# Idle products on a zero tile, setup loads in one queue, and another order of stages

### Which function is being tuned?

```python
x = L0_attn_x                                   # (8, 256, 128), one sequence per core
xn = _layernorm(x)
x = x + block_A(xn) + cell_B(xn)                # block_A: 16-head attention with relative positions, Wo, norm, W1, W2, norm
                                                # cell_B, below: a chain of six 8-head attentions
...
for c in range(6):                              # cell_B
    q = ew[c, 0] * (nodes[in_q] @ We[eq] + be[eq])          # in_q = c - 1
    k = ew[c, 1] * (nodes[in_k] @ We[ek] + be[ek])
    v = ew[c, 2] * (nodes[in_v] @ We[ev] + be[ev])
    nodes[c] = act_w[c] * _mha(q, k, v, Wq[c], Wk[c], Wv[c], Wo[c]) + q
...
xn = _layernorm(x)
x = x + state_space_block(xn) + experts(xn)     # a selective scan of 16 states with a feed-forward behind it; 8 experts, top 2
```

### What does the change do?

The bfloat16 identity and its load are gone; idle products read the zero tile, and `prep_t` waits for the normed input alone. All setup loads are issued by SyncE in one queue: input, first cut of the first pack (now laid out as identity, columns, then weights), the rest of that pack, the weights of block_A, then the other packs. `warm` has 32 products in place of 22. Idle products may now also stand ahead of `bcdt`, `state`, `spread_c` and `expert`; the new list gives none to these. The list has another order of stages, 77 idle products in place of 74 (53 in place of 50 ahead of `z_t`, 4 new ones ahead of `inproj`, none any more ahead of the first `max` of three attentions), and some results are in other banks of PSUM.

```diff
 SCHEDULE = """
-prep_root prep_stats prep_apply warm fold_q.0 prep_t fold_v.0 fold_k.0 a_write v.0 pads k.0 fold_k.1 aproj q.0 fold_v.1 bias.0 max.B.0+2 max.B.1
+prep_stats prep_apply warm fold_q.0 prep_t fold_v.0 fold_k.0 v.0 k.0 fold_k.1 q.0 prep_root fold_v.1 aproj top.B.0 a_write max.B.0 max.B.1 bias.0
...
-out.B.5 end_y ctx.5+1 node.5 n0_root z_t+50 end_apply inproj expert.0 end_x n0_stats xc n1_apply conv dt_fold.1 expert.1 silu.0 bc bcdt soft expert.2
-expert.3 dtx w_down.5 expert.4 state.0 scan.0 state.1 decay.0 spread_c.0 expert.5 state.2 decay.1 expert.6 mix.0 spread_c.1 state.3 expert.7
+end_apply ctx.5 node.5+2 z_t+53 end_x n0_stats n1_apply inproj+4 xc expert.0 expert.1 conv dt_fold.1 bc n0_root bcdt silu.0 soft expert.2 dtx expert.3
+expert.4 state.0 spread_c.0 state.1 decay.0 expert.5 state.2 scan.0 decay.1 expert.6 spread_c.1 state.3 mix.0 expert.7 spread_c.2 scan.1 decay.2
...
-        ident = first_pack[:, PACK:PACK + P]
+        FIRST_AT = t["b_first"].shape[1] - PACK
+        FIRST_CUT = FIRST_AT + PACK_AT["we_k"]
+        ident = first_pack[:, 0:P]
...
-        ident_bf = sb("ident_bf", [P, P], BF16)
...
-            sp.dma_start(first_pack[:, FIRST_CUT:PACK], t["b_first"][:, FIRST_CUT:PACK]).then_inc(s_rest, 16)
+            sp.dma_start(first_pack[:, 0:FIRST_CUT], t["b_first"][:, 0:FIRST_CUT]).then_inc(s_first, 16)
+            sp.dma_start(first_pack[:, FIRST_CUT:], t["b_first"][:, FIRST_CUT:]).then_inc(s_rest, 16)
+            sp.dma_start(waq[:, :, :], t["a_w"]).then_inc(s_load_a, 16)
             sp.dma_start(packs[1], t["b_pack"][:, 0, :]).then_inc(s_pack[0], 16)
-            sp.dma_start(waq[:, :, :], t["a_w"]).then_inc(s_load_a, 16)
...
-            warm = ident_bf[:, :].unsqueeze(1).to_broadcast([P, 2, P])
+            warm = idle[:, :].unsqueeze(1).to_broadcast([P, 2, P])
 
             def busy(o, *stage):
                 for _ in range(BUSY[stage]):
-                    pe.matmul(o[:, 0:2 * P], ident_bf[:, :], warm, start=True, stop=True)
+                    pe.matmul(o[:, 0:2 * P], idle[:, :], warm, start=True, stop=True)
...
             def prep_t(b):
-                pe.wait_ge(s_bf16, 16 * N_BF16)
                 pe.wait_ge(*norm_steps["prep"].at(b, APPLIED))
...
             def expert(b, i):
                 e, k = i // 2, i % 2
+                o = take(b, ("h", i))
+                busy(o, "expert", i)
                 pe.wait_ge(*zme_done.at(b, 1))
                 if k == 0:
                     pe.wait_ge(up_in[e], 16)
-                o = take(b, ("h", i))
...
-            act.dma_start(first_pack[:, PACK:], t["b_first"][:, PACK:]).then_inc(s_first, 16)
-            act.dma_start(first_pack[:, 0:FIRST_CUT], t["b_first"][:, 0:FIRST_CUT]).then_inc(s_first, 16)
-            act.dma_start(ident_bf[:, :].bitcast(U16), t["ident_bf"]).then_inc(s_bf16, 16)
...
-N_FIRST, N_BF16 = 2, 1
-WARM_UP = 22
-FIRST_CUT = PACK_AT["we_k"]
+N_FIRST = 1
+WARM_UP = 32
```

More of the change, by code:

```diff
@@ L78 @@
 SCHEDULE = """
-prep_root prep_stats prep_apply warm fold_q.0 prep_t fold_v.0 fold_k.0 a_write v.0 pads k.0 fold_k.1 aproj q.0 fold_v.1 bias.0 max.B.0+2 max.B.1
-top.B.0 bias.1 k.1 max.B.2 scaled.0 w_down.0 top.B.1 rows.B.0 rows.B.1 top.B.2 scaled.1 fold_v.2 max.B.3 w_up.0 score.B.0 top.B.3 t_rows.0 fold_q.1
-bias.2 exp.B.0 rows.B.2 rows.B.3 v_read fold_q.2 exp.B.1 t_rows.1 score.B.1 score.B.2 exp.B.2 fold_q.3 exp.B.3 fold_k.2 table score.B.3 fold_v.3
-out.B.0 values.B.0.0 values.B.0.1 fold_k.3 post_b.0+1 fold_q.4 fold_v.4 ctx.0 node.0 fold_k.4 bias.3 a_stack top.B.4 q.1 top.B.5 v.1 bias.4 top.B.6
@@ L83 @@
[L83 to L94, removed]
@@ L95 @@
-top.B.20 max.B.21 ab_t v.5 max.B.22 ff_root rows.B.20 w_up.3 max.B.23 top.B.21 rows.B.21 rows.B.22 exp.B.20 att top.B.22 score.B.20 score.B.21
-top.B.23 w_up.4 end_root w_up.5 exp.B.21 ff_y rows.B.23 score.B.22 score.B.23 values.B.5.0 values.B.5.1 post_b.5 exp.B.22 exp.B.23 ff_apply dt_fold.0
-out.B.5 end_y ctx.5+1 node.5 n0_root z_t+50 end_apply inproj expert.0 end_x n0_stats xc n1_apply conv dt_fold.1 expert.1 silu.0 bc bcdt soft expert.2
-expert.3 dtx w_down.5 expert.4 state.0 scan.0 state.1 decay.0 spread_c.0 expert.5 state.2 decay.1 expert.6 mix.0 spread_c.1 state.3 expert.7
@@ L99 @@
[L99 to L102, removed]
@@ L103 @@
-n2_root h_t+2 expert_y.5 ffn.0 expert_y.6 ffn.1 expert_y.7 ffn_out store total
+prep_stats prep_apply warm fold_q.0 prep_t fold_v.0 fold_k.0 v.0 k.0 fold_k.1 q.0 prep_root fold_v.1 aproj top.B.0 a_write max.B.0 max.B.1 bias.0
+top.B.1 k.1 max.B.2 scaled.0 top.B.2 bias.1 rows.B.0 w_down.0 t_rows.0 rows.B.1 fold_v.2 max.B.3 top.B.3 score.B.0 exp.B.0 pads fold_q.1 rows.B.2
+fold_q.2 exp.B.1 rows.B.3 score.B.1 exp.B.2 score.B.2 fold_k.2 fold_q.3 exp.B.3 t_rows.1 table score.B.3 a_stack v_read fold_v.3 out.B.0 values.B.0.0
@@ new lines @@
+values.B.0.1 bias.2 fold_k.3 post_b.0 fold_q.4 scaled.1 fold_v.4 ctx.0 node.0 fold_k.4 q.1+2 bias.3 top.B.4 top.B.5 t_rows.2 late.0 v.1 top.B.6
+max.B.4 max.B.5 k.2 max.B.6 rows.B.4 rows.B.5 max.B.7 score.B.4 late.1 exp.B.4 rows.B.6 rows.B.7+2 score.B.5 top.B.7 score.B.6 exp.B.5 exp.B.6
+values_a fold_k.5 score.B.7+1 max.A.0 scaled.2 top.A.0 values.B.1.0 values.B.1.1 max.A.1 w_up.0 post_b.1 top.A.1 max.A.2 exp.B.7 out.B.1 ctx.1 top.A.2
+node.1 max.A.3 top.A.3 q.2 v.2 rows.A.0 top.B.8 max.B.8 w_up.1 max.B.9 fold_q.5 top.B.9 top.B.10 t_rows.3 scaled.3 k.3 max.B.10 rows.B.8 rows.B.9
@@ new lines @@
+max.B.11 top.B.11 score.B.8 exp.B.8 rows.A.1 rows.B.10+5 rows.B.11 exp.B.9 exp.B.10 exp.B.11 score.B.9 score.B.10 fold_v.5 rows.A.2 out.B.2 rows.A.3
+top.A.4 bias.4 score.B.11 max.A.4 w_down.1 late.2 values.B.2.0 values.B.2.1 exp.A.0 score.A.0 pos.0 post_b.2 top.A.5 max.A.5 ctx.2 node.2+1 exp.A.1
+score.A.1 q.3 k.4 top.B.12 top.B.13 out.A.0 max.B.12 max.B.13 values.A.0.0 max.B.14 top.B.14 top.B.15 exp.A.2 top.A.6 max.B.15 rows.B.12 pos.1
+rows.B.13 v.3 w_down.2 consts score.A.2 exp.A.3 post_a.0 max.A.6 pos.2 score.A.3 rows.B.14 w_up.2 rows.B.15+4 exp.B.12 exp.B.13 rows.A.4 add.0
@@ new lines @@
+score.B.12 score.B.13 out.A.1 values.A.1.0 top.A.7 scaled.4 score.B.14 score.B.15 post_a.1 max.A.7 rows.A.5 values.B.3.0 exp.B.14 exp.B.15 out.B.3
+values.B.3.1 pos.3 rows.A.6 o_write rows.A.7 post_b.3 score.A.4 exp.A.4 score.A.5 bias.5 ctx.3 exp.A.5 bias_end node.3 exp.A.6 score.A.6 score.A.7
+exp.A.7 q.4 values.A.2.0 max.B.16 top.B.16 out.A.2 scaled.5 xn_bo values.A.3.0 out.A.3 rows.B.16 post_a.2 post_a.3 wo_root o_read top.B.17 score.B.16
+max.B.17 exp.B.16 top.B.18 v.4 gather max.B.18 top.B.19 max.B.19 rows.B.17 w12 rows.B.18 score.B.17 exp.B.17 rows.B.19 bias_ff score.B.18 score.B.19
@@ new lines @@
+values.B.4.0 w_up.3 exp.B.18 values.B.4.1 post_b.4+2 exp.B.19 out.B.4 wo_y ctx.4+1 node.4 k.5 q.5 ab_t ff_root wo_apply w_down.3 w_up.4 top.B.20
+max.B.20 att max.B.21 v.5 max.B.22 top.B.21 top.B.22 rows.B.20 max.B.23 rows.B.21 w_up.5 rows.B.22 score.B.20 exp.B.20 top.B.23 exp.B.21 score.B.21
+rows.B.23 score.B.22 ff_y exp.B.22 score.B.23 dt_fold.0 exp.B.23 values.B.5.0 values.B.5.1 post_b.5 ff_apply w_down.4 end_root out.B.5 w_down.5 end_y
+end_apply ctx.5 node.5+2 z_t+53 end_x n0_stats n1_apply inproj+4 xc expert.0 expert.1 conv dt_fold.1 bc n0_root bcdt silu.0 soft expert.2 dtx expert.3
@@ new lines @@
+expert.4 state.0 spread_c.0 state.1 decay.0 expert.5 state.2 scan.0 decay.1 expert.6 spread_c.1 state.3 mix.0 expert.7 spread_c.2 scan.1 decay.2
+w_up.6 router mix.1 scan.2 expert.8 decay.3 rank expert.9 skip mix.2 sum.0 add.1 silu.1 state.4 scan.3 expert_y.0 sum.1 spread_c.3 decay.4 mix.3 add.2
+state.5 add.3 decay.5 w_up.7 scan.4 add.4 sum.2 expert.10 spread_c.4 expert.11 state.6 expert.12 scan.5 expert.13 w_down.6 state.7 mix.4 mix.5 sum.3
+decay.6 spread_c.5 scan.6 w_down.7 expert.14 sum.4 mix.6 scan.7 decay.7 add.5 mix.7 expert.15 spread_c.6 sum.5 silu.2 spread_c.7 sum.6 n0_apply silu.3
@@ L104 @@
+expert_y.1 silu.4 y silu.5 silu.6 sum.7 expert_y.2 add.6 silu.7 x2 n2_root n2_stats n2_apply expert_y.3 expert_y.4 h_t expert_y.5 ffn.0 expert_y.6
+ffn.1 expert_y.7 ffn_out add.7 total store
 """.split()
 BANKS = (
-    "0120120120121212121021021021021020201201202020210210212120120120120101012012012020210345672013720172017017217107127121"
-    "727272172172107210721"
+    "0120120120202020202102102102102121201201212121021021020201201201201212121021021010210345672013720172012012172702712712"
+    "727272172721702170217"
@@ L160, in hybrid_layers @@
         first_pack = sb("first_pack", [P, t["b_first"].shape[1]])
-        ident = first_pack[:, PACK:PACK + P]
+        FIRST_AT = t["b_first"].shape[1] - PACK
+        FIRST_CUT = FIRST_AT + PACK_AT["we_k"]
+        ident = first_pack[:, 0:P]
         sel = sb("sel", [3 * 32, 32], BF16)
         idle = sb("idle", [P, P], BF16)
-        ident_bf = sb("ident_bf", [P, P], BF16)
         lower = sb("lower", [P, EX, EX])
         half_neg = sb("half_neg", [P, 2])
-        ewb = first_pack[:, PACK + P:PACK + P + 4 * NODES]
-        cols = first_pack[:, PACK + P + 4 * NODES:]
```

(16 more changed lines are left out.)

### Where does the old version spend its time?

One profiled execution on the slowest core, in us unless ns is written; L12 is line 12 of the kernel. 1 busy time (PEld: TensorE's weight loads), 2 busy tenths in 40 slices (PEclk: granted clock), 3 DMA queues, 4 the chain that ended last, 5 costly groups with the idle time before them and its releaser, 6 DMA issues.

```text
span 232.0 us, 4359 instructions; the slowest of 8 cores (227.4 to 232.0 us)
## 1 busy us (share of the span) xinstructions
PE 213.6 (92%) x1668; PEld 153.5 (66%) x1668; DVE 115.4 (50%) x227; ACT 119.1 (51%) x211; POOL 50.4 (22%) x62
## 2 busy tenths in 40 slices
PE   7299999999999999899998999989895999999994
PEld 5298776867667666556565666658682676675994
DVE  1113822372664436525045148235338899997622
ACT  2024554356237552674825543710599699798050
POOL 6894000000500000000000020123003954960400
PEclk9659997999999999999999999988999579999999
DMA  6995901449637751000003000053000004001000
GB/s 105 286 333 180 134 3 20 46 88 174 59 82 189 214 191 62 0 3 0 3 0 48 0 0 3 1 157 118 0 0 0 4 0 136 0 0 48 0 3 23
DMA packets 25908, 15.73 MB, mean 68 GB/s; under 512 B 18288, under 2 KB 22272, under 8 KB 25888
## 3 DMA queue, kind: packets, MB, share of 16 engines
q1 hardware_dynamic: 25456, 15.12, 27.1%
q10 hardware_dynamic: 432, 0.33, 0.6%
HBM read 14.27 MB, written 1.18 MB: 67 GB/s over the span
## 4 chain that ended last, share of the span: by engine, by line
PE 81%; ACT 6%; DVE 5%; DMA 4%; issue 2%; ACTq 0%
PE strips L794 11%; PE strips L823 10%; PE attn_out L837 7%; PE ps L1042 5%; PE ps L810 5%; PE ps L986 5%; DMA ident_bf<-in_ident_bf 4%; PE strips L625 3%; DVE row_max_B L1370 3%; PE ps L1055 3%; PE attn_out L1055 3%; PE ps L729 3%; PE ps L861 2%; PE ps L740 2%; PE attn_out L843 1%
## 5 line engine op out<-in xcount | busy, mean ns | idle before, releaser
L1141 ACT ACTIVATE probs<-strips 128x1024 f32<-128x1024 f32 x32 | 32.0, 1022 | 21.3 <-PE strips L823 19.4
L1370 DVE TENSOR_REDUCE row_max_B<-strips 128x4 f32<-128x1024 f32 x24 | 28.9, 1222 | 23.8 <-PE strips L794 23.6
L823 PE MATMUL strips<-q_heads_b,k_heads_b 32*128 32x256 f32 x192 | 22.7, 399 | 0.2 <-DVE row_max_A L1370 0.2
L794 PE MATMUL strips<-k_heads_b,q_heads_b 32*128 32x256 f32 x192 | 21.1, 399 | 1.0 <-DVE row_max_B L1370 0.6
L1370 DVE TENSOR_REDUCE row_max_A<-strips 128x4 f32<-128x1024 f32 x8 | 9.7, 1223 | 17.4 <-PE strips L794 17.4
L823 PEld LDWEIGHTS strips<-q_heads_b,k_heads_b 32*128 32x128 f32 x192 | 14.7, 184 | 4.0 <-issue 1.7
L794 PEld LDWEIGHTS strips<-k_heads_b,q_heads_b 32*128 32x128 f32 x192 | 13.3, 184 | 5.7 <-issue 2.5
L1699 POOL TENSOR_TENSOR hb<-nt,wmk 128x1024 f32<-128x1024 f32 x5 | 11.7, 2353 | 23.1 <-DVE wmk L1494 16.6
L1657 POOL TENSOR_TENSOR rstd_wo<-veps_wo,half_neg 128x2 f32<-128x2 f32 x1 | 0.7, 727 | 72.0 <-DVE veps_wo L1339 72.0
L1133 ACT ACTIVATE q_heads_b<-ps,bias_q 64x256 f32<-64x256 f32 x24 | 11.2, 468 | 8.1 <-PE ps L810 7.7
L1516 DVE TENSOR_TENSOR_SCAN hb<-strips,hb 128x1024 f32<-128x1024 f32 x6 | 13.7, 2286 | 0.2 <-POOL hb L1699 0.2
(11 more groups left out here) (332 smaller groups left out, 431.6 us busy)
## 6 DMA issues: line engine op xcount, KB each, us to landing
pos<-t_scr SPq DMA_DIRECT2D x16, 192.0 KB
w_e<-in_w_e SPq DMA_DIRECT2D x8, 256.0 KB, 6.8
probs<-in_w_e SPq DMA_DIRECT2D x8, 256.0 KB, 4.5
pack_room<-in_b_pack SPq DMA_DIRECT2D x2, 640.0 KB, 12.0
hb<-in_b_pack SPq DMA_DIRECT2D x2, 640.0 KB, 14.2
work<-in_b_pack SPq DMA_DIRECT2D x1, 640.0 KB, 9.6
t_scr<-table_row SPq DMA_DIRECT2D x16, 32.0 KB, 3.1
w_f<-in_w_f SPq DMA_DIRECT2D x2, 256.0 KB, 4.5
```

The lines of the kernel that those rows point to most:

```text
L794: mm = pe.matmul(o[:, (2 * h + qc) * L:(2 * h + qc + 1) * L], head_of(q_heads, kind, u, h, qc * P, P), head_of(k_heads, kind, u, h, 0, L), ...
L823: mm = pe.matmul(o[:, (2 * h + kc) * L:(2 * h + kc + 1) * L], head_of(k_heads, kind, u, h, kc * P, P), head_of(q_heads, kind, u, h, 0, L), ...
L1141: act.activation(heads.rearrange("p h a b -> p (h a b)"), strip_half(b, "score", kind, u), ACT.Exp).then_inc(s_exp, 1)
L1370: dve.tensor_reduce(out=top.rearrange("p q h -> p h q"), in_=strip_half(b, "max", kind, u).rearrange("p (h q t) -> p h q t", h=UNIT, q=HAL ...
```

### What were the times without the change?

| What | Before |
|---|---|
| Median of three runs | 234.15 us |
| The three runs | 232.73, 234.15, 238.36 us |
| Profiled execution, its own time | 234.03 us |
| Span of its slowest core | 232.0 us (cores 227.4 to 232.0) |
| TensorE busy | 213.6 us, 92% of the span |
| VectorE, ScalarE, GpSimd busy | 115.4, 119.1, 50.4 us |
| Share of TensorE in the chain that ended last | 81% |

### What happened to the run time?

New time over old: 0.9718, so faster.

| What | Before | After |
|---|---|---|
| Median | 234.07 us (4 runs, 232.73 to 238.36) | 228.74 us (4 runs, 226.92 to 235.01) |
| Ratio of the runs compared, 95% interval | | 0.9718 (0.9671 to 0.9766) |
| Profiled execution, its own time | 234.03 us | 226.92 us |
| Span of its slowest core (all cores) | 232.0 us (227.4 to 232.0) | 225.0 us (221.6 to 225.0) |
| TensorE busy | 213.6 us, 92% | 209.7 us, 93% |

The ratio is 6.6 us of 234.07. In many executions, whatever the kernel, cores of one die run at a lower clock and take some us longer; the ratio leaves these out, the medians and ranges of all runs do not.

What follows compares the result with a forecast made beforehand. TensorE was taken to bound the kernel; 2.8 us from earlier transposes and 3 us from a held clock make 5.8 us, so 234.15 - 5.8 gives about 228.4 us, with 224.5 to 232.5 us holding it 8 times in 10.

Steps and rivals of the forecast that it cites:

- the load of the bfloat16 identity is on the path: At the start, this load lands 9.78 us after its issue, delaying the input's transposes to 11.57 us; the change removes it.
- The transposes at about 8.8 us: At the start, the input's transposes were to come 2.8 us sooner than 11.57 us.
- 32 warm products that take 6.3 us: At the start, TensorE's warm products were to take about 32/22 of 4.32 us and last until about 8 us.
- the clock stays up: After the warm products, hardly a pause, so 6 us of TensorE work at half clock should take 3 us.
- The two terms: Both at the start: transposes 2.8 us sooner, and half-clock work taking 3 us instead of 6; together 5.8 us.
- the zero tile costs what the identity did: In the idle products, reading the zero tile was to cost the same as reading the identity.
- three more idle products under half a microsecond: On TensorE, the three added idle products were to cost under half a microsecond.
- the new order is worth nothing either way: In the attention stages, reordering was to gain or lose nothing, since TensorE is busy there nearly all the time.
- the second stretch at half clock: From 180 to 185 us, VectorE is busy for 4.85 us of 5, so little gain was expected.
- The way to the other side: Strongest slower case: queue gives back the freed load time and a pause opens ahead of the scan; 238.7 us, chance 0.05.
- One queue giving back what the identity's load frees: Part of the slower case: setup loads sharing one queue lose what removing the identity's load gained; no separate size.
- A new pause ahead of the scan: Part of the slower case: the new order opens a pause, putting 9 us of work at half clock, adding 4.5 us.

### Why the prediction held, and which of its terms were off

The forecast was 228.4 us by a gain of 5.8 us at the start; 228.74 us were measured, a ratio of 0.9718 (0.9671 to 0.9766), or 6.6 us. The main cause is the start of the program: TensorE begins the first attention 5.6 us sooner (first `max` products at 15.0 instead of 20.6 us, medians of eight cores), and with the old order of stages put back, it still began at 15.4 and 15.1 us in two profiled executions. In its best run that kernel took 227.85 us, against 226.84 us for the whole change and 233.2 to 234.2 us for the kernel before on that chip; on another chip its best was 232.44 us, because one core stayed at half clock from 28 to about 45 us while the other seven ended by 226.3 us.

- That the load of the bfloat16 identity is on the path and the change takes it off: right. With that load and its wait alone taken away, and all else as before, the transposes of the input came at 8.1 instead of 10.9 us and the first `max` 2.7 us sooner.
- The transposes at about 8.8 us, 2.8 us sooner, behind 32 warm products that take 6.3 us and last to 8 us: too little. The sum itself does not come out, since the products start at 0.98 us and 6.3 us more is 7.3 us. And they ended at 6.46 us on the slowest core (5.9 to 7.4 us on the eight), because they were sized by the mean of the 22 of before, which ran at half clock for most of their time (421 ns in the median, 272 ns at best): on the slowest core of either execution the 22 took 4.32 us and the 32 5.48 us. The transposes came at 7.2 us, 3.7 us sooner. The first cut of the first weight pack landed at 6.4 us on the slowest core, just as the products ended.
- That the clock stays up, and 6 us of work at half clock take 3 us: the mechanism is right, the size is not. The granted clock was 1.00 from 6 to 18 us, where it had been 0.67 and 0.50. But with 1 warm product in place of 32, and the transposes as early as in the changed kernel, the first `max` came at 16.8 instead of 15.0 us: the clock is worth 1.8 us. A faster TensorE caught up with the loads: from 6 to 12 us it is busy for 4.86 of 6 us, with 0.95 us of waiting for the second cut of the first pack. The two terms, 2.8 and 3.0 us forecast, are 3.7 and, as the rest of 5.6 us, about 1.9 us. That their errors cancel, and the sum of 5.8 us comes out, is luck.
- That the zero tile costs what the identity did, and three more idle products under half a microsecond: right. With the clock up, the 50 idle products ahead of the stage `z_t` took 5.62 us with the identity and 5.62 us with the zero tile alone put in its place; the 53 of the changed kernel took 5.95 us, 0.33 us more. Over the whole list the idle products did not grow from 74 to 77: the words add up to 85 before and 77 after, and the traces have 74 and 66 products, as a number at a `rows.B` word does nothing; so there are eight fewer. The zero tile's worth is that no load stands behind it. Whether zeros make the clock fall more or less often, the runs do not settle: it fell in these 50 products on four cores of eight before and on five with the zero tile alone.
- That the new order is worth nothing either way: missed by up to about 1 us. It is 1.1 us shorter from the first `max` to the last cell node that feeds another (111.8 against 112.9 us; six idle products fewer in that stretch, some 0.7 us by estimate, are part of the same edit), gives 0.7 us back ahead of the scan, and in the best runs the whole change is 1.0 us ahead of the same kernel with the old order; the order alone took 232.2 to 232.9 us, against 233.8 us for the kernel before beside it.
- The measured 6.6 us exceed the 5.6 us of the start by 1.0 us. From the slowest core before to the slowest after, the profiled executions gain 6.1 us up to the first `max` (21.2 against 15.1 us) and 0.9 us behind it (210.8 against 209.9 us to the end). A short loss of the clock between 28 and 40 us costs a core 1.6 us and met five of the eight cores before and three after, but it met both of these, so the 0.9 us are not its work. Two candidates are left: the new order, and a second loss in the idle products ahead of `z_t`, which took 6.86 us on the slowest core before (clock 0.68 from 155 to 160 us) and 5.95 us on the one after. One execution of each does not settle their shares.
- Little from the second stretch at half clock: right for the slowest core, which still reads 0.50, from 175 to 180 us. Two cores of the eight read 1.00 there after the change, and these two end first, at 221.6 and 222.5 us.
- The way to the other side had two parts. One queue giving back what the identity's load frees did not happen: with the loads in one queue the first cut landed 4.2 to 5.2 us after its issue on the eight cores instead of 6.1 to 7.1 us, although it had grown from 192 to 290.5 KB. A new pause ahead of the scan did open, a wait of 0.72 us for the folded weights `w_dt`, but it added no work at half clock: on the slowest core the late half clock amounts to about 10 us before (175 to 190 us) and about 10 us after (170 to 185 us), an estimate from the clocks of these stretches.

The Trainium skill, "TensorE: Matmul & The Clock Gate", Part 1, says that the throttled clock is the resting state and that activity releases it. The trace agrees: on the slowest core of the changed kernel the first 13 warm products took 2.75 us and the last 14 took 1.69 us, and with the zero tile alone the same four products behind the transposes took 1.91 us on a core that had paused for 2.58 us and 1.10 us on one that had paused for 0.33 us.

What is left open: the single queue and the count of 32 were not separated. One core of the run with the zero tile alone, on which the first cut happened to land early, had its first `max` at 14.6 us with the loads still in two queues, so on that core an early landing was enough, whichever engine issued the load.

### What carries over to other kernels?

Look in the chain of waits for loads that exist only to keep an engine busy: an operand of idle work is best made on the chip. Warm-up work has to last until about when the first real operand lands (here a pause of 0.33 us kept the clock, and pauses of 1.31 to 2.58 us lost it); size it by its durations at the clock it will have, and read what a held clock is worth from the time to the next wait, since an engine that runs faster soon stands before the next load. Where one core sets the time, read the starts of a few landmarks on all cores before a difference is put down to the change.

### What did the runs show of the hardware?

The clock can fall on one core and stay up on another at the same place of the program, and the profile need not show a pause ahead of it. With the new start and the old order of stages, cores 4 and 5 lost it between 28 and 29 us, after TensorE had been busy for all of the time from 18 to 28 us, and core 6, as busy, kept it (1.00). Core 5 had it back within 4 us, core 4 after about 17 us, and core 4's span was 6 us longer. In the run with one warm product the clock column of core 3 reads 1.00 for the first 18 us, although its products up to 15 us have the durations of the lower level (0.77 for 0.46 us): the column does not always show the level from which a run starts, and durations have to be read beside it. In that same execution all cores had a granted clock of 0.81, neither of the two levels (1.2 and 2.4 GHz), from 165 to 170 us and from 200 to 220 us, and some of them fell to half clock between; core 1, busy time by stretch:

```profile
165.00:170.00 5.00, 5.00 (x20) 4.11 (x20) 2.42 (x8) 4.20 (x9) 0.00 (x0) 0.81 0.00 0
...
200.00:220.00 20.00, 19.93 (x105) 15.07 (x104) 13.02 (x25) 10.64 (x15) 5.17 (x6) 0.81 0.05 14
```

The Trainium skill, "TensorE: Matmul & The Clock Gate", section "Seeing it yourself", tells of a current limit that takes a die to 13/16 of the clock. The value, 0.8125, agrees with 0.81; what set it off, no run here shows.
